# Attention's probabilities times values with high and low parts packed side by side, and normalising moved to GpSimd

**Trace summary.** The page is one execution under the profiler, slowest core; times in us unless marked ns, Lnnn a source line. Parts: engine busy times, 40 slices in busy tenths (PEclk is TensorE's granted clock), DMA queues, the critical chain, the costliest instruction groups (busy, mean ns, idle before and its releaser), DMA issues.

```text
span 1231.2 us, 18249 instructions
## 1 busy us (share of the span) xinstructions
PE 1104.0 (90%) x5716; PEld 930.4 (76%) x5717; DVE 890.8 (72%) x1747; ACT 566.0 (46%) x988; POOL 177.0 (14%) x180
## 2 busy tenths in 40 slices
PE   4899999999999999999988778952899999999991
PEld 3687888878888888888777768942788888888881
DVE  5588777887777877778886998957366666466544
ACT  3567555665555665556644322222145444343330
POOL 2500000000000000000001322233011111011100
PEclk9999999999999999999999878865899999999996
DMA  6110111101111001110003110052335565256005
GB/s 256 43 42 3 44 43 43 43 0 43 43 43 43 6 36 43 43 43 30 13 1 125 47 44 0 1 204 87 144 112 215 180 227 207 106 188 231 30 22 222
DMA packets 19445, 101.40 MB, mean 82 GB/s; under 512 B 3345, under 2 KB 3345, under 8 KB 12241
## 3 DMA queue, kind: packets, MB, share of 16 engines
q1 hardware_dynamic: 16288, 90.74, 20.4%
q0 software_dynamic: 3120, 10.23, 2.5%
HBM read 91.78 MB, written 9.18 MB: 82 GB/s over the span
## 4 chain that ended last, share of the span: by engine, by line
PE 63%; DVE 20%; issue 7%; ACT 6%; DMA 2%; DVEq 0%; POOL 0%; ACTq 0%; SPq 0%; POOLq 0%
PE proj L1234 7%; PE proj L1235 7%; PE proj L1236 7%; ACT qbd_hi L573 3%; PE gate L1234 3%; PE gate L1235 3%; PE gate L1236 3%; PE up L1236 3%; PE mix L1234 3%; PE up L1234 3%; PE up L1235 3%; PE y_ps L1234 3%; PE y_ps L1236 3%; PE y_ps L1235 3%; DVE v_lo L775 3%
## 5 line engine op out<-in xcount | busy, mean ns | idle before, releaser
L775 DVE TENSOR_TENSOR w_lo<-w_raw,w_hi 128x2048 fp32r<-128x2048 f32 x46 | 104.0, 2289 | 44.3 <-ACT w_hi L709 39.0
L616 ACT ACTIVATE keys<-proj 64x512 fp32r<-64x512 f32 x128 | 75.8, 592 | 102.8 <-PE proj L1236 100.3
L414 POOL TENSOR_TENSOR qbd_lo<-qT,qbd_hi 32x256 fp32r<-32x256 f32 x64 | 47.8, 747 | 515.9 <-PE score L1302 512.3
L621 ACT ACTIVATE soft<-soft,neg_max 128x512 f32<-128x512 f32 x128 | 92.7, 724 | 60.6 <-DVE neg_max L866 60.1
L775 DVE TENSOR_TENSOR keys<-proj,keys 64x512 fp32r<-64x512 f32 x128 | 88.2, 689 | 43.3 <-ACT keys L616 40.9
L709 ACT ACTIVATE w_hi<-w_raw 128x2048 fp32r<-128x2048 f32 x48 | 90.0, 1909 | 51.2 <-PE y_ps L1236 29.3
L1234 PE MATMUL proj<-wv_hi,ctx_hi 128*128 128x512 f32 x256 | 104.6, 409 | 0.0
L1234 PE MATMUL proj<-ctx_hi,wk_hi 128*128 128x512 f32 x256 | 100.0, 391 | 0.9 <-ACT qT L593 0.9
L1236 PE MATMUL proj<-wv_hi,ctx_lo 128*128 128x512 f32 x256 | 100.5, 392 | 0.0
L1235 PE MATMUL proj<-wv_lo,ctx_hi 128*128 128x512 f32 x256 | 100.1, 391 | 0.0
L1235 PE MATMUL proj<-ctx_lo,wk_hi 128*128 128x512 f32 x256 | 99.9, 390 | 0.0
(11 more groups left out here) (260 smaller groups left out, 2935.4 us busy)
## 6 DMA issues: line engine op xcount, KB each, us to landing
w_raw<-in_gate_up SPq DMA_DIRECT2D x16, 2048.0 KB, 7.7
ctx_raw<-in_ctxT SPq DMA_DIRECT2D x16, 1024.0 KB, 5.2
w_raw<-in_down SPq DMA_DIRECT2D x16, 1024.0 KB, 4.8
mask_raw<-in_mask SPq DMA_DIRECT2D x32, 128.0 KB, 5.1
w_raw<-results SPq DMA_DIRECT2D x8, 512.0 KB, 7.3
resid<-in_x SPq DMA_DIRECT2D x2, 1024.0 KB, 7.7
l_raw<-in_wk SPq DMA_DIRECT2D x2, 1024.0 KB, 5.9
normed_rows<-xn SPq DMA_DIRECT2D x8, 256.0 KB, 6.4
```

Of the source, the lines that this page charges most:

```text
L414: nc.gpsimd.tensor_tensor(qbd_lo[rows, :, h // 2, cols], qT[rows, :, bass.ds(b * SEQ, SEQ)], qbd_hi[par][rows, :, h // 2, cols].bitcast(F3 ...
L616: nc.scalar.activation(keys[own, j, half, :], proj[u % 2][own, :], ACT.Copy).then_inc(kv_hi, 1)
L621: nc.scalar.activation(probs[:, j % 4, :], scores[:, j % 2, :], ACT.Exp, bias=neg_max[:, j:j + 1], accum_out=row_sum[:, j:j + 1]).then_inc ...
L775: return nc.vector.tensor_tensor(out_lo, whole, hi.bitcast(F32), ALU.subtract)
```

**Timings so far.**

| what | value |
|---|---|
| median of 3 runs | 1234.39 us (1232.84 to 1234.9) |
| profiled execution, its own time | 1232.9 us |
| its span in the trace | 1231.2 us |
| TensorE busy | 1104.0 us, 90% |
| VectorE busy | 890.8 us, 72% |
| ScalarE busy | 566.0 us, 46% |
| GpSimd busy | 177.0 us, 14% |
| attention, 266 to 580 us (8 batches): TensorE busy | 305.69 of 314 us |
| the same: VectorE, ScalarE, GpSimd busy | 250.62, 185.87, 26.96 us |
| the same: granted TensorE clock | 1.00 |

**Computes.**

```python
def _L0_xattn_ref(q, k, v, mask, wq, bq, wk, wv, bv, wf, bf):
    qh = (q @ wq + bq).reshape(bs, -1, N_HEAD, D_K).transpose(0, 2, 1, 3)
    kh = (k @ wk).reshape(bs, -1, N_HEAD, D_K).transpose(0, 2, 1, 3)
    vh = (v @ wv + bv).reshape(bs, -1, N_HEAD, D_K).transpose(0, 2, 1, 3)
    attn = jnp.einsum('bhqd,bhkd->bhqk', qh, kh) / temperature
    m0 = mask[:, None, :, :] == 0
    attn = jnp.where(m0, -jnp.inf, attn)
    attn = jax.nn.softmax(attn, axis=-1)
    attn = jnp.where(m0, 0.0, attn)
    out = jnp.einsum('bhqk,bhkd->bhqd', attn, vh)
    return out.transpose(0, 2, 1, 3).reshape(bs, -1, D_MODEL) @ wf + bf

x = x + _L0_xattn_ref(_layernorm(x, axis=-1), ctx_1024, ctx_1024, mask, ...)
x = x + _L0_attn_ref(_layernorm(x, axis=-1), ...)      # linear recurrences
x = x + _L0_ffn_ref(_layernorm(x, axis=-1), ...)       # 8 experts, top 2
```

**Change tried.** The values' high and low parts of one pair of heads stand side by side as the 128 columns of one operand (`v_both`), and the probabilities' high and low parts as 256 columns of the other (`pt_both`). One matmul then gives all four partial products of a pair, in different quarters of a PSUM bank. ScalarE copies one quarter to SBUF (`mixed_copied`), and VectorE adds it and a third quarter; low by low is dropped. A batch has four such groups of two pairs, on two banks; the fourth is done in the next batch (B), behind K0. The values' bias is added later, in `attended_high` and `attended_rest`. The normalising multiplication moves from VectorE to GpSimd. The scores are negated, so that the minimum is the negated maximum at once, and the context is split in two halves.

```diff
-ATTENTION = ["K0", "K1", "O", "S0", "K2", "S1", "S2", "K3", "S3", "T0", "S4", "V0", "T1", "S5", "S6", "T2", "V1",
-             "T3", "V2", "S7", "T4", "T5", "V3", "T6", "T7", "A0", "A1", "A2", "A3"]
+ATTENTION = ["K0", "B", "K1", "S0", "K2", "O", "S1", "S2", "K3", "S3", "T0", "S4", "V0", "T1", "S5", "S6", "T2", "V1",
+             "T3", "S7", "V2", "T4", "T5", "V3", "T6", "A0", "T7", "A1", "A2"]
+ATTENTION_DVE = ["K0", "B", "K1", "L", "M0", "K2", "R0", "M1", "O", "M2", "R1", "K3", "R2", "M3", "T0", "R3", "M4", "V0",
+                 "R4", "T1", "M5", "M6", "R5", "T2", "R6", "V1", "T3", "M7", "V2", "R7", "T4", "T5", "V3", "C", "T6",
+                 "X0", "T7", "X1", "Q", "X2"]
+ATTENTION_ACT = ["K0", "B", "K1", "H", "E0", "K2", "E1", "E2", "K3", "E3", "T0", "E4", "V0", "T1", "E5", "Q", "E6", "T2", "V1",
+                 "T3", "E7", "V2", "T4", "T5", "V3", "C", "T6", "X0", "T7",
+                 "X1", "X2"]
...
+                for j in range(PAIRS):
+                    pool.wait_ge(r_done, b * 8 + j + 1)
+                    nc.gpsimd.tensor_tensor(probs[:, j % 4, :], probs[:, j % 4, :], row_inv[:, j:j + 1].to_broadcast([P, KEYS]),
+                                            ALU.mult).then_inc(p_done, 1)
+                pool.wait_ge(p_done, b * 8 + PAIRS)
...
-                nc.scalar.activation(ctx_hi[:, :, :], ctx_raw[:, :, :], ACT.Copy).then_inc(ctx_hi_done, 1)
+                for half in range(2):
+                    cs = slice(2 * half, 2 * half + 2)
+                    nc.scalar.activation(ctx_hi[:, cs, :], ctx_raw[:, cs, :], ACT.Copy).then_inc(ctx_hi_done, 1)
...
+            def mixed_copied(b, bank):
+                act.wait_ge(a_mm, b * 4 + bank + 1)
+                if not (isinstance(b, int) and b == 0 and bank < 2):
+                    act.wait_ge(a_out, b * 8 + bank * 2 - 2)
+                nc.scalar.activation(partly[:, bank % 2, :].rearrange("p (g n) -> p g n", g=2),
+                                     mix[bank % 2][0:64, :].rearrange("p (g l n) -> p g l n", g=2, l=2)[:, :, 1, :],
+                                     ACT.Copy).then_inc(a_copied, 1)
+
+            def attended_high(b):
+                act.wait_ge(a_out, b * 8)
+                for c in range(C):
+                    last = nc.scalar.activation(aT_hi[:, c, :], aT[:, c, :], ACT.Identity, bias=bv_col[:, c:c + 1])
+                last.then_inc(at_hi, 1)
...
                         nc.vector.tensor_tensor_reduce(out=scores[:, j % 2, :], in0=score[j % 2][:, :],
-                                                       in1=mask_add[:, par, :], scale=SCALE, scalar=-3e38, op0=ALU.add,
-                                                       op1=ALU.max, accum_out=row_max[:, j:j + 1]).then_inc(s_masked, 1)
-                        dve.wait_ge(s_masked, b * 8 + j + 1)
-                        nc.vector.tensor_scalar(neg_max[:, j:j + 1], row_max[:, j:j + 1], -1.0, None,
-                                                ALU.mult).then_inc(s_neg, 1)
+                                                       in1=mask_add[:, :], scale=-SCALE, scalar=3e38, op0=ALU.add,
+                                                       op1=ALU.min, accum_out=neg_max[:, j:j + 1]).then_inc(s_masked, 1)
...
-                        dve.wait_ge(r_done, b * 8 + j + 1)
-                        nc.vector.tensor_scalar(probs[:, j % 4, :], probs[:, j % 4, :], row_inv[:, j:j + 1], None,
-                                                ALU.mult).then_inc(p_done, 1)
...
+                groups, rows = slice(bank // 2 * 2, bank // 2 * 2 + 2), [64 * (bank % 2) + DK * h for h in range(2)]
+                got = mix[bank % 2][:, :].rearrange("p (g l h n) -> p g l h n", g=2, l=2, h=2)
+                dve.wait_ge(a_copied, b * 4 + bank + 1)
+                sums = partly[:, bank % 2, :].rearrange("p (g h n) -> p g h n", g=2, h=2)
+                nc.vector.tensor_tensor(sums, got[0:64, :, 0, :, :], sums, ALU.add).then_inc(a_part, 1)
+                dve.wait_ge(a_part, b * 4 + bank + 1)
+                for h in range(2):
+                    low = got[64 + DK * h:64 + DK * h + DK]
+                    nc.vector.tensor_tensor(aT[rows[h]:rows[h] + DK, groups, SEQ * par:SEQ * par + SEQ], low[:, :, 0, h, :],
+                                            sums[DK * h:DK * h + DK, :, h, :], ALU.add).then_inc(a_out, 1)
+
+            def attended_rest(tile):
+                dve.wait_ge(at_hi, tile + 1)
+                for c in range(C):
+                    last = nc.vector.scalar_tensor_tensor(aT_lo[:, c, :], aT[:, c, :], bv_col[:, c:c + 1],
+                                                          aT_hi[:, c, :].bitcast(F32), ALU.add, ALU.subtract)
+                last.then_inc(at_lo, 1)
...
+            def mixing(b, first, bank):
+
+                if bank == 0:
+                    pe.wait_ge(kv_lo, b * 8 + 8)
+                if not (first and bank < 2):
+                    pe.wait_ge(a_out, b * 8 + 2 * bank - 2)
+                for n, m in enumerate((4 * (bank // 2) + bank % 2, 4 * (bank // 2) + bank % 2 + 2)):
+                    pe.wait_ge(pt_lo_done, b * 8 + m + 1)
+                    for kt in range(C):
+                        last = pe.matmul(mix[bank % 2][:, 256 * n:256 * n + 256],
+                                         v_both[:, kt, m, :, :].rearrange("p l n -> p (l n)"), pt_both[:, :, m, kt, :],
+                                         start=kt == 0, stop=kt == C - 1)
+                last.then_inc(a_mm, 1)
```

More of the change, by code:

```diff
@@ L14 @@
 MASKED = -1e30
-ALIVE = -1e29
+DEAD = 1e29
 F32, F32R, I32, U32 = mybir.dt.float32, mybir.dt.float32r, mybir.dt.int32, mybir.dt.uint32
@@ L93, in program @@
             keys = sa("keys", [P, C, 2, KEYS], F32R)
-            v_hi, v_lo = sa("v_hi", [P, C, D], F32R), sa("v_lo", [P, C, D], F32R)
-            pt_hi, pt_lo = sa("pt_hi", [P, PAIRS, C, P], F32R), sa("pt_lo", [P, PAIRS, C, P], F32R)
+            v_both = sa("v_both", [P, C, PAIRS, 2, 64], F32R)
+            pt_both = sa("pt_both", [P, 2, PAIRS, C, P], F32R)
             qT = sa("qT", [P, C, TOK], F32)
@@ L100, in program @@
             mask_raw = sa("mask_raw", [P, KEYS], I32)
-            mask_add = sa("mask_add", [P, 2, KEYS], F32)
+            mask_add = sa("mask_add", [P, KEYS], F32)
             aT = sa("aT", [P, C, P], F32)
+            partly = sa("partly", [64, 2, 256], F32)
             aT_hi, aT_lo = sa("aT_hi", [P, C, P], F32R), sa("aT_lo", [P, C, P], F32R)
@@ L105, in program @@
             bq_col, bv_col = sa("bq_col", [P, C], F32), sa("bv_col", [P, C], F32)
-            row_max, neg_max = sa("row_max", [P, PAIRS], F32), sa("neg_max", [P, PAIRS], F32)
+            neg_max = sa("neg_max", [P, PAIRS], F32)
             row_sum, row_inv = sa("row_sum", [P, PAIRS], F32), sa("row_inv", [P, PAIRS], F32)
@@ L109, in program @@
             scores, probs = soft[:, 0:2, :], soft[:, 2:6, :]
-            wq_hi, wq_lo = (t[:, 0:C, :, :].rearrange("p j c n -> p j (c n)") for t in (pt_hi, pt_lo))
+            wq_hi, wq_lo = (pt_both[:, n, 0:C, :, :].rearrange("p j c n -> p j (c n)") for n in range(2))
             wq_raw, wk_raw = qT[:, 0:2, :], qT[:, 2:4, :]
@@ L115, in program @@
             xn = soft[:, 4:6, :]
-            xT_hi, xT_lo = [keys[:, :, 0, :], v_hi], [keys[:, :, 1, :], v_lo]
+            second_half = v_both[:, :, :, :, :].rearrange("p k j l n -> p (k j l n)").rearrange("p (l c n) -> p l c n", l=2, c=C)
+            xT_hi, xT_lo = [keys[:, :, 0, :], second_half[:, 0, :, :]], [keys[:, :, 1, :], second_half[:, 1, :, :]]
             proj = [placed(a, "psum", f"proj{n}", [P, 512], F32) for n in range(2)]
@@ L231, in program @@
         kv_mm, kv_hi, kv_lo = sem("kv_mm"), sem("kv_hi"), sem("kv_lo")
-        s_mm, s_masked, s_neg, e_done = sem("s_mm"), sem("s_masked"), sem("s_neg"), sem("e_done")
+        s_mm, s_masked, e_done = sem("s_mm"), sem("s_masked"), sem("e_done")
         r_done, p_done, t_mm, pt_hi_done, pt_lo_done = sem("r_done"), sem("p_done"), sem("t_mm"), sem("pt_hi_done"), sem("pt_lo_done")
-        a_mm, a_out, alive_done = sem("a_mm"), sem("a_out"), sem("alive_done")
+        a_mm, a_part, a_out, alive_done = sem("a_mm"), sem("a_part"), sem("a_out"), sem("alive_done")
+        a_copied = sem("a_copied")
         at_hi, at_lo, o_mm, o_done = sem("at_hi"), sem("at_lo"), sem("o_mm"), sem("o_done")
@@ L317, in load @@
                 else:
-                    sp.wait_ge(ctx_lo_done, b)
+                    sp.wait_ge(ctx_lo_done, b * 2)
                 sp.dma_start(ctx_raw[:, :, :], ctxT[b].rearrange("p (c n) -> p c n", c=C)).then_inc(ctx_in, 16)
@@ L596, in _ @@
                     queries(0, 0)
+            def mixed_copied(b, bank):
[10 more added lines that the diff above has]
+                last.then_inc(at_hi, 1)
             def batch(b, par, tile):
                 for step in ATTENTION_ACT:
[L600 to L603, removed]
+                    what, j = step[0], int(step[1:] or 0)
```

(73 more changed lines are left out.)

**Outcome.** The edit cost 10.9% of the run time.

The changed kernel takes 1368.47 us (1367.01 to 1370.81, 4 runs) against 1234.09 us: 10.9% slower, a ratio of 1.1092 with a 95% interval of 1.1072 to 1.1112.

The account below looks back on a forecast made before the run. TensorE was taken to bound the attention: K0 comes at 7.05 us instead of 7.50, but the fourth group's 1.0 us follows it, so a batch grows by 0.5 us, 7 us over 15 hand-overs: 1240 us, range 1222 to 1254.

Parts of the forecast that it names:

- The side: Whole kernel: slower than before, at a chance of 0.60, against 0.29 for faster and 0.11 for within 0.2%.
- The 39.2 us a batch: Attention stage: the time taken for each batch, with TensorE busy for over 38 us of it.
- The wait of A2 for X0: End of a batch: the third product group waits 3 us for VectorE to bring out the first group's bank.
- the context's low part: VectorE after V3: both halves of ctx_lo take 2.29 us, ahead of bringing out the first product group.
- this tail: End of the attention, after the last batch: it gets shorter and gives back a little time.
- The wait for the values' low part: TensorE at the end of a batch: its 0.73 us wait for v_lo goes.
- Less work on TensorE: Probabilities times values: 32 matmuls a batch instead of 48, 3.9 us instead of 5.83, 1.9 us less per batch.
- GpSimd normalises ahead of the transposes: Attention: GpSimd, nearly idle, takes over the normalising and works well ahead of TensorE's transposes; no time counted.
- VectorE does not bound: Attention: VectorE loses eight normalisings of about 0.5 us a batch, which gains nothing as it is not the limit.
- The output's longer path: Output product: it may wait some 0.2 us a batch for the longer chain of attended_high and its rest.

Follow-up runs that it names:

- E3: Not a follow-up run: a step in ScalarE's list, the exponential of the last masked pair; it has no measured time of its own as a kernel.

**Why the prediction was wrong.**

The forecast was 1240 us, within 1222 to 1254; the kernel takes 1368.47 us. The side was right, though mostly for a reason that the forecast did not have, and the size by a factor of over 20 too small (6 us of loss against 134).

**The main cause is the new order of steps on VectorE and ScalarE in the middle of a batch.** With these two lists put back in the changed kernel, and packing and GpSimd's normalising left in, it takes 1259.18 us: 109 of the 134 us. VectorE's list put back alone is worth 81 us of that (1287.21 us), ScalarE's on top of it the other 28. VectorE's new list puts the mask of a pair behind the copy of the keys (K3, then M3) and behind the transpose copy and the reciprocal of earlier pairs (T0, R3, M4), while ScalarE's has that transpose copy behind the exponential of the last masked pair (E3, T0). So mask, exponential, copy, copy, reciprocal, mask run one after another on two engines in turns, 2.9 us for this round (M3's end at 350.9 us, M4's at 353.8 us), where the old list had two masks ahead. TensorE, which before was busy for 305.7 of 314 us, then waits for a free score buffer (43.7 us in all) and for transposes (28.9 us). The Trainium skill, PSUM — Partial Sum Buffer, section Engine vs sequencer instructions, has the queues of ScalarE and VectorE as strict FIFO; the trace agrees: the scores for M4 were done at 347.93 us, and VectorE stood idle for 1.50 us in front of T0's copy before it came to M4 at 353.13 us.

**The step that failed.** The prediction said that what moves the end is TensorE's own work or a wait that reaches it, and then looked for such waits only behind V3. It had the two new lists before it and took their middle as neutral, without following one round of M, E, R and T (mask, exponential, reciprocal, transpose copy) through both. The runs show 109 us of loss there, where it had put none. The 39.2 us a batch that it started from, with TensorE busy for over 38 of them, are those of every second batch only; 14 batches took 38.06 us on average.

**The wait of A2 for X0: right, and somewhat undersized.** A2 is the third group of products of probabilities and values; it reuses the bank of the first, so VectorE must have brought that one out (X0), and X0 stood behind the split of the next context. The prediction had A2 6.0 us behind V3's end, K0 at 7.05 us instead of 7.50, and the batch 0.5 us longer, since the fourth group comes behind K0. From the start of V3's last product, which lies 0.4 us earlier, it was 6.95 us to A2 and 8.0 us to K0 in the changed kernel, against 7.89 before: some 0.6 us more than forecast. The term that was too small is the context's low part: 2.29 us had been taken, its two halves took 3.26 us, as GpSimd builds the next low queries at that time; the other terms together came 0.4 us shorter.

With the old order restored, K0 came after 7.65 us (319.35 to 327.00 us), only 0.2 us more than forecast, yet 14 batches took 39.43 us each against 38.06, 1.4 us more. Most of what the forecast lacked there are two waits elsewhere in the batch: from 78 to 600 us TensorE waited 7.7 us for neg_max and 4.3 us for aT_lo, some 0.9 us a batch. That the place of the split makes most of the remaining 25 us is shown by moving it behind X0: A2's wait fell from 30.8 to 3.4 us and the time from 1259.18 to 1237.69 us, where the steady batch is 37.92 us. The last 3 us against before lie in the last batch, 44.2 us against 40.3 from the last product of one V3 to that of the next, with a wait of 5.7 us for a score buffer (before 3.2 us for keys), and behind it: from V3's last product to the end are 579.3 us (from 656.6 us) against 577.0 (from 654.2 us). The prediction had this tail shorter.

**The wait for the values' low part: forecast to go, and it grew.** The prediction took the 0.73 us of it as gone. With both the old order and the moved split it was 1.22 us at 311.22 us, and 19.2 us in all against 11.4 before: only one transpose step (T6) now stands between V3 and the first product, where there were two (T6, T7).

**Less work on TensorE: right in the count, and worth nothing in the time.** 512 products at about 0.12 us each instead of 768 are 31 us less. In the changed kernel they were turned into waiting by the chain and, at the end of the batch, by A2. With the old order and the moved split the waits in the attention were 45.1 us (for v_both, neg_max, aT_lo and aT) against 19.5 before, so 25.6 of the 31 us still came back as waits. That kernel, at 1237.69 us, is 11 us slower than the kernel before with nothing but the normalising moved (1226.29 us): no run shows a gain of the packing.

**The clock: not foreseen.** From 100 to 500 us the granted clock was 1.00 before and 0.96 in the changed kernel. Behind the 2.16 us wait that ended at 353.88 us it was 0.57 from 354 to 358 us, near the lower of its two levels, and products of 512 columns took 0.63 us instead of 0.39. With the old order restored it was 1.00 again, so this cost goes with the order's waits and is part of the 109 us; its own size was not measured. The Trainium skill, TensorE: Matmul & The Clock Gate, section HAM oscillation — how this bites in real kernels, tells of a loop in which each wait for a DMA sends the array back to half rate. The waits here are for VectorE; for this one the trace agrees: 1.00 from 350 to 354 us, 0.57 from 354 to 358 us.

**GpSimd normalises ahead of the transposes: right on the whole.** In the changed kernel TensorE's weight loads for the transposes waited for it 15 times, 12.6 us in all and 0.8 us at most. Moved alone in the kernel before, the normalising makes it 8 us faster (1226.29 us); moved back in the changed kernel, it makes it 20 us slower (1388.46 us). The prediction counted nothing for it. It said that VectorE does not bound; but in the new order VectorE was in the chain, and with the operation back on it TensorE's wait for neg_max grew from 43.7 to 66.4 us. By which path the kernel before gains its 8 us is not shown.

**The output's longer path: right in kind.** 0.2 us a batch had been allowed for the wait of the output product; that for aT_lo, its low operand, was 5.1 us in seven tiles, 0.73 us a tile or 0.36 us a batch.

**What to carry to other kernels.**

When a change comes with new lists of steps, follow one full round of the dependence cycle through the lists of all engines, step by step, before counting work: a producer put behind the consumer of its own last result closes a loop across engines that no busy share shows. Here 109 us were lost to an order of steps that the packing did not need. The 31 us of saved matmul time did not come back with the old order either: work taken from an engine counts only where the results that it then waits for come sooner as well. Parts of a change have signs of their own: try each of the parts and the order apart.

**What the runs showed of the hardware that was not expected.**

**VectorE and GpSimd slow each other.** The context's low part, VectorE with both inputs in SBUF, from the timeline of the changed kernel:

```profile
322.41 4.87 POOL L418 TENSOR_TENSOR qbd_lo<-qT,qbd_hi 32x256 fp32r<-32x256 f32 x4 [0.33 <-POOL soft L425]
323.43 3.26 DVE L803 TENSOR_TENSOR ctx_lo<-ctx_raw,ctx_hi 128x1024 fp32r<-128x1024 f32 x2 [0.25 <-ACT ctx_hi L577]
```

and from that of the run with the old order and the split behind X0, where GpSimd is done by then:

```profile
313.95 2.36 DVE L799 TENSOR_TENSOR ctx_lo<-ctx_raw,ctx_hi 128x1024 fp32r<-128x1024 f32 x2
```

Together both are slower: 3.26 us instead of 2.36, and GpSimd's four operations 4.87 us instead of 3.22 us in the kernel before. VectorE's operations with one input in PSUM kept their time (pt_both 682 ns on average and 0.68 us at 326.62 us, beside GpSimd; before 681 ns). The Trainium skill, GPSIMD Engine Reference, section Key points, states contention on the shared SBUF interfaces for VectorE instructions with two SBUF inputs; the trace agrees.

**GpSimd's multiplication by a column was quick.** 128 x 512 with one factor a single column per partition took 1040 ns. Its operations on two whole 128 x 512 operands took longer in the kernel before: 1823 ns for an addition (resid<-resid,aT), and between 1.25 and 2.66 us for a multiplication (key_value<-key_exp,x2T).
